# Loading the first two expert weight matrices in two column halves in place of four quarters

## The diff under test

W1 and W2 are loaded in two parts of 1024 columns, issued after fc = 7 and 15, in place of four of 512 after fc = 3, 7, 11 and 15. TensorE waits for them at fc = 0 and 8. W3 keeps its two parts.

```diff
@@ -37,7 +37,7 @@
     "d_l a_ln a_rs a_nb d_xn p_t st_x0 st_x1 p_r d_r st_k0 st_k1 p_v st_v0 st_v1 "
     "pj0 pj1 p_lk p_lv d_lk p_lat p_s a_e d_m p_av a_n d_n d_rc d_at "
     "p_o d_x2 a_ln2 a_rs2 d_l2 st_x20 st_x21 st_x22 st_x23 st_xg st_xg1 p_t2 p_g d_rt a_ez d_wp p_p d_sl d_rb d_pq d_hp p_it d_it d_ix "
-    "ld_w0 ld_w1 ld_w2 ld_w3 ld_v0 ld_v1 "
+    "ld_w0 ld_w1 ld_v0 ld_v1 "
     "ld_g0 ld_g1 ld_g2 ld_g3 ld_g4 ld_g5 ld_g6 ld_g7 p_xt "
     "p_uv a_su d_h p_y a_y p_yt st_y0 st_y1 st_y2 st_y3 "
     "d_cb st_o st_o0"
@@ -314,7 +314,7 @@
             if i == 3 and g == 0:
                 more.append((0.3, 0.6, [("GX", 0, k) for k in range(8)]))
             if i == 3 and g == 3:
-                more.append((0.0, 0.01, [("WL", 0, x) for x in range(6)]))
+                more.append((0.0, 0.01, [("WL", 0, x) for x in range(4)]))
                 for k in range(8):
                     more.append((0.6 + 0.04 * k, 1.0, [("XT", 0, k)]))
                 more.append((0.96, 1.0, [("XO", x) for x in (13, 14, 15)]))
@@ -387,8 +387,8 @@
                     yield ("YT", p - 1, fc // 2) + pj.one()
                 elif fc % 4 == 3 and part == 1:
                     yield ("YT", 15, fc // 4) + pj.one()
-                if h == 1 and e < 7 and fc % 4 == 3:
-                    yield ("WL", e + 1, fc // 4)
+                if h == 1 and e < 7 and fc % 8 == 7:
+                    yield ("WL", e + 1, fc // 8)
                 if part == 1 and fc == 3:
                     for j in range(3):
                         yield ("CX", j)
@@ -417,7 +417,7 @@
                         if p < 14:
                             yield ("GX", p + 2, k)
                 if h == 1 and e < 7 and oc % 4 == 3:
-                    yield ("WL", e + 1, 4 + oc // 4)
+                    yield ("WL", e + 1, 2 + oc // 4)
                 if part == 1 and oc % 2 == 1:
                     yield ("CB", oc // 2)
                     yield ("CS", oc // 2)
@@ -821,16 +821,16 @@
                             for r in range(2):
                                 g_.wait_ge(S[f"st_k{r}"], 16 * 40)
                                 g_.wait_ge(S[f"st_v{r}"], 16 * 32)
-                        if part < 4:
-                            cs = slice(512 * part, 512 * (part + 1))
+                        if part < 2:
+                            cs = slice(1024 * part, 1024 * (part + 1))
                             if e:
-                                g_.wait_ge(S["p_uv"], 32 * (2 * e - 1) + 8 * (part + 1))
+                                g_.wait_ge(S["p_uv"], 32 * (2 * e - 1) + 16 * (part + 1))
                             for dst, src in ((w1_sb, w1), (w2_sb, w2)):
                                 g_.dma_start(out=dst[:, :, cs],
                                              in_=src[e].rearrange("(c p) n -> p c n", p=128)[:, :, cs]
                                              ).then_inc(S[f"ld_w{part}"], 16)
                         else:
-                            x = part - 4
+                            x = part - 2
                             cs = slice(512 * x, 512 * (x + 1))
                             if e:
                                 g_.wait_ge(S["p_y"], 16 * (2 * e - 1) + 8 * (x + 1))
@@ -1044,7 +1044,7 @@
                         for b in range(2):
                             pe.wait_ge(S[f"pj{b}"], in_place[b])
                     if h == 0 and fc % 4 == 0 and gg == 0:
-                        pe.wait_ge(S[f"ld_w{fc // 4}"], 32 * (e + 1))
+                        pe.wait_ge(S[f"ld_w{fc // 8}"], 32 * (e + 1))
                     slot_free(old, slot)
                     for kc in range(8):
                         for x, w in ((0, w1_sb), (1, w2_sb)):
```

## The computation

```python
def _L0_ffn_ref(x, Wg, W1, W2, W3):          # E = 8, TOP_K = 2, D = 1024, H = 2048
    logits = jnp.einsum('bsd,de->bse', x, Wg)
    top_vals, top_idx = jax.lax.top_k(logits, TOP_K)
    probs = jax.nn.softmax(top_vals, axis=-1)
    onehot = jax.nn.one_hot(top_idx, E, dtype=x.dtype)
    weights = jnp.einsum('bsk,bske->bse', probs, onehot)
    out = jnp.zeros_like(x)
    for e in range(E):
        u = jnp.einsum('bsd,dh->bsh', x, W1[e])
        v = jnp.einsum('bsd,dh->bsh', x, W2[e])
        h = u * jax.nn.sigmoid(u) * v
        y = jnp.einsum('bsh,hd->bsd', h, W3[e])
        out = out + y * weights[..., e][..., None]
    return out
```

## The kernel as it stood

| what | us |
|---|---|
| time, median of 3 runs | 2918.3 (2908.22 to 2987.12) |
| profiled execution, its own time | 2916.1 |
| its span on the slowest core (core 0) | 2914.6 |
| spans of the eight cores | 2853.4 to 2914.6 |
| TensorE matmul busy, core 0 | 2525.4 (87%) |
| chain that ended last: DMA, of it w_sb<-w | 13%, 6% |
| W1, W2 loads after issue, median to landing (64 of 1024 KB) | 27.6 |
| W3 loads after issue, median to landing (16 of 2048 KB) | 50.7 |

### Its profile

The page is one execution under the profiler, slowest core; times in us unless marked ns, Lnnn a source line. Parts: engine busy times, 40 slices in busy tenths (PEclk is TensorE's granted clock), DMA queues, the critical chain, the costliest instruction groups (busy, mean ns, idle before and its releaser), DMA issues.

```text
span 2914.6 us, 69430 instructions; the slowest of 8 cores (2853.4 to 2914.6 us)
## 1 busy us (share of the span) xinstructions
PE 2525.4 (87%) x24086; PEld 1525.9 (52%) x24118; DVE 1429.3 (49%) x2616; ACT 1777.5 (61%) x2686; POOL 422.9 (15%) x521
## 2 busy tenths in 40 slices
PE   3577798999999999999999999888889898898881
PEld 1343344444434334333333332378888798888881
DVE  4456565755446544344433321355554565555655
ACT  2355545887767787776888889644444454454541
POOL 1111111111011000002100010022113121231213
PEclk9798899999999999999999999989999999999995
DMA  7566744556444446334433359409797897988959
GB/s 166 117 174 173 207 157 153 170 161 227 124 145 150 152 140 202 116 104 132 118 99 105 99 119 196 113 30 168 132 179 127 141 173 130 181 134 143 181 133 314
DMA packets 251261, 436.06 MB, mean 150 GB/s; under 512 B 26150, under 2 KB 147110, under 8 KB 250928
## 3 DMA queue, kind: packets, MB, share of 16 engines
q0 software_dynamic: 149648, 200.84, 36.3%
q1 hardware_dynamic: 101280, 230.79, 26.7%
HBM read 449.82 MB, written 116.39 MB: 194 GB/s over the span
## 4 chain that ended last, share of the span: by engine, by line
PE 68%; DMA 13%; issue 6%; ACT 6%; DVE 5%; SPq 1%; another core or an unknown queue 1%; POOL 1%; DVEq 0%; ACTq 0%; POOLq 0%
PE pAV L977 16%; PE pS L956 11%; PE PJ L919 8%; PE pS L1051 8%; PE PJ L927 8%; DMA w_sb<-w 6%; PE pS L1065 4%; PE pAV L1051 4%; ACT probs L1148 3%; PE pAV L1065 3%; DMA xs<-xt 2%; PE PJ L987 2%; PE PJ L1030 2%; PE PJ L1075 1%; DVE st L1225 1%
## 5 line engine op out<-in xcount | busy, mean ns | idle before, releaser
L1148 ACT ACTIVATE probs<-pS 128x1024 bf16<-128x1024 f32 (+3 forms) x1280 | 1071.8, 906 | 302.4 <-PE pS L956 294.1
L977 PE MATMUL pAV<-probs,vr 128*128 128x512 bf16 (+3 forms) x2560 | 675.2, 351 | 12.7 <-DVE probs L1281 10.5
L956 PE MATMUL pS<-qT,kr 64*128 64x512 bf16 (+3 forms) x2560 | 455.7, 353 | 19.2 <-ACT probs L1148 17.3
L1051 PE MATMUL pS<-xT,w_sb 128*128 128x0 bf16 x5632 | 363.9, 221 | 33.6 <-issue 23.3
L956 PEld LDWEIGHTS pS<-qT,kr 64*128 64x128 bf16 x2560 | 132.7, 93 | 486.3 <-issue 474.6
L1245 DVE TENSOR_TENSOR tt<-PJ,tab 128x1024 bf16<-128x1024 f32 x160 | 194.9, 1219 | 335.0 <-PE PJ L919 324.0
L1051 PEld LDWEIGHTS pS<-xT,w_sb 128*128 128x128 bf16 x5632 | 329.2, 98 | 42.4 <-issue 39.0
L1179 ACT ACTIVATE su<-pS 128x512 bf16<-128x512 f32 x330 | 197.0, 597 | 179.5 <-PE pS L1051 162.3
L919 PE MATMUL PJ<-xnT,wk_sb 128*128 128x512 bf16 x1024 | 255.7, 396 | 55.2 <-DVE xto L1263 30.3
L977 PEld LDWEIGHTS pAV<-probs,vr 128*128 128x128 bf16 x2560 | 172.3, 98 | 243.0 <-issue 190.2
L1464 DVE TENSOR_TENSOR hT<-su,pS 128x512 bf16<-128x512 bf16 x330 | 226.6, 687 | 146.4 <-ACT su L1179 141.7
(11 more groups left out here) (153 smaller groups left out, 2398.7 us busy)
## 6 DMA issues: line engine op xcount, KB each, us to landing
w_sb<-w POOLq DMA_DIRECT2D x64, 1024.0 KB, 27.6
vr<-v_scr SPq DMA_DIRECT2D x160, 384.0 KB, 4.6
kr<-k_scr SPq DMA_DIRECT2D x160, 256.0 KB, 3.7
xs<-xt SPq DMA_DIRECT2D x64, 512.0 KB, 5.0
w_sb<-w POOLq DMA_DIRECT2D x16, 2048.0 KB, 50.7
y_scr<-ysb SPq DMA_DIRECT2D x128, 256.0 KB, 7.4
v_scr<-vext POOLq DMA_DIRECT2D x64, 384.0 KB, 3.8
k_scr<-kab POOLq DMA_DIRECT2D x64, 256.0 KB, 3.1
```

Source lines behind the costliest of these rows:

```text
L956: m = pe.matmul(pS[n % 2][:, hh, off:512], kr[c % NKV][hs, ks], qt[hs, pr % 2, off:512])
L977: m = pe.matmul(pAV[:, hh, off:512], vr[c % NKV][:, s % 8, 64 * hh:64 * hh + 128], probs[n % 4][:, hh, off:512], start=False, stop=(s == 1 ...
L1051: m = pe.matmul(pUV[slot][:, x, :].shape_from_register(sr[gg]), w[:, kc, 128 * fc:128 * (fc + 1)], xT[:, kc, 512 * gg:512 * (gg + 1)].shap ...
L1148: a_.activation(probs[n % 4][:, :, off:512], pS[n % 2][:, :, off:512], AF.Exp, scale=SCALE).then_inc(S["a_e"], 1)
```

## Expected

The prediction took the expert stage to be bound by weight loads: 8.2 us later issue minus 5 us saved by longer packets, about 3.2 us for each of seven experts, +22 us, 2940 us; range 2895 to 2980 us.

## On the chip

The kernel now needs 1.2% more time.

| what | before | after |
|---|---|---|
| median, us | 2920.8 (4 runs) | 2946.7 (4 runs, 2938.0 to 2953.1) |
| ratio to before, 95% interval | | 1.0116 (1.0080 to 1.0153) |
| profiled execution, its own time, us | 2916.1 | 2952.2 |
| its span and slowest core | 2914.6, core 0 | 2950.6, core 6 |

The change makes the kernel 1.2% slower by the ratio, some 34 us; the two medians lie 26 us apart.

The account below looks back on a forecast made before the run.

Parts of the forecast that it names:

- The delay: Expert stage, first issue of each reload: 8.2 us later, moving the end of loading, 7 x 8.2 = 57 us.
- The saving by longer packets: Expert stage, W1 and W2 loads: 20 ns saved for each of 256 pairs on each engine, 5 us an expert.
- The sum: Expert stage: 8.2 - 5 = about 3.2 us for each of seven experts, +22 us, giving 2940 us.
- The strongest case for a time that is not slower: Weight loads: a 2 KB packet costs 175 ns, saving 13 us an expert, about 2887 us; faster had chance 0.12.
- No other wait is expected to grow much: TensorE's waits in the expert stage: the halves should land ahead of their first use; no size given.
- the loads set the pace: Expert stage: loads, not multiplications, bound the 122.4 us period, about 19 us dead time plus some 103 us saturated loading.

## Looking back

### Why the prediction was right, and where it was not

The prediction was a small slowdown within 2%, 2940 us; measured were 2946.7 us, 1.16% over before by the ratio.

**The main cause.** The change costs time because the first part of an expert's weights is issued about 8 us later, while the DMA engines have little else to do: in such a gap of core 6 (2198 to 2226 us, after the change) all queues together kept them about 12% busy. One expert's weights take most of one expert's time to load (95.8 of 116.0 us before), so the period of a reload is the loading plus the gap in which no weights can be issued, because the buffers are still being read. The gap grew from 20.2 to 28.1 us, and on core 6 TensorE waited 49.8 us for weights in place of 15.4. With four quarters as before and only the first quarter issued 8 us later, the kernel took 2969 and 2971 us in its two clean runs, against 2906 us for the kernel before on that chip; with the first issue left early and only the last two quarters joined into one half it took 2898 us. So the late issue causes the loss, and the larger part does not.

**The delay** was put at 8.2 us an expert, by the distance between the issues of the first two quarters. By that much the gap was to grow; it grew by 7.9 us over all cores. This step held.

**The saving by longer packets** was put at 5 us an expert: 20 ns for each pair of short packets joined into a long one, from 112 ns for 1 KB and 205 ns for 2 KB in another stage. This term was mis-sized. The loading shrank by 3.0 us over all cores and by 1.8 on the six other than 0 and 1; against the kernel with only the first quarter late, which starts as late as the change but has short packets alone, it shrank by 2.3 (95.1 to 92.8). The packet prices were about right: over all reloads 1 KB took 117.0 ns before and 2 KB 213.0 after, 21 ns less than two short ones. What failed was to take all of that packet time as loading time. Packet times overlap (in 2100 to 2140 us of core 2 before, those of the software queue alone make 103.5% of the time of the 16 engines), and why only a part of the saving reached the loading is not settled.

The sum thus becomes 7.9 - 3.0 = 4.9 us for each of seven reloads, 34 us, in place of 3.2 and 22. Measured were 26 us between the medians, 34 by the ratio and 36 between the profiled executions. With the saving as measured, 1.8 to 3.0 us, the prediction's own sum would have given 2955 to 2963 us, further from the 2946.7 us than its 2940: the direction was earned, and how near the number came is in part luck. The strongest case for a time that is not slower, a 2 KB packet at 175 ns, did not come about.

The Trainium skill, page "DMA: Bandwidth & Descriptors", section "Anatomy of one DMA — SWDGE (gpsimd) path", gives one DMA a fixed cost of about 2.0 us beside its bytes. Paid one after the other, the four DMAs spared in a reload would by this figure of the Trainium skill give back an estimated 8 us, as much as the delay takes. Here they do not add up so: with further loads waiting behind, four DMAs fewer and 4096 packets fewer gave 3.0 us together.

**"No other wait is expected to grow much"**, because both halves should land ahead of their first use, was wrong. On core 6 TensorE waited 35.4 us for the second half, in the middle of the first multiplication, a wait that the kernel before did not have. The step left out that a delay of the whole queue shows up at the first part that is not yet there: in one reload the second half lands 63 us after the first issue (2101.62 to 2164.95) and TensorE wants it after about 56 (its last work before that wait ends at 2158). It did not change the forecast time, because this wait takes the place of a wait for the third matrix. With the second half split again, so that TensorE waits for a quarter there, the wait at the first multiplication vanished, the waits for the third matrix rose to 59.5 us, and the kernel was 1.7% slower than before, not faster.

**The slowest core** was not spoken of in the prediction. Before, cores 0 and 1 had the longest periods from one reload to the next (120.0 and 119.3 us, of them 100.1 and 98.7 loading) and the other six 113.6 to 116.3; after, all eight stand between 119.6 and 123.0. Core 0, from which the prediction read its rows, hardly changed (120.2 after), and cores 2 to 7 grew by 5 to 7 us. The waits of TensorE for weights say the same: before 43.0 and 38.9 us on cores 0 and 1 and only 9.7 to 15.7 on the other six, after 44.0 to 55.6 on all eight. So that the loads set the pace, which the prediction read from core 0, held only just on six of the eight cores. Why cores 0 and 1 loaded more slowly in the one profiled execution of before is not settled.

### What to carry to other kernels

When a stage is paced by loads into buffers that are still being read, the first issue of a reload counts most: here a first issue 8.2 us later made the gap 7.9 us longer, and no later part made up for it. So make the first part small and early (a first part smaller than a quarter was not tried); parts behind it, where the queue already has a backlog, may be large, as the 2898 us with a half at the end show. And before a new wait is taken for the cause of a loss, split it away: if the same microseconds come back at the next load, it only shows where the queue's end was noticed.

### What the hardware showed that was not expected

On core 6, after the wait of 6.9 us for the second half, TensorE ran at a granted clock of 0.50 (1.2 of 2.4 GHz) for the next 4.1 us and at 0.99 in the 16 us after that. The columns are the stretch and its length, the busy us of PE, PEld, DVE, ACT and POOL with their counts, the granted clock, the DMA share and GB/s; then the first matmuls after the wait, from the timeline of PE:

```profile
2157.60:2164.90 7.30, 0.47 (x9) 0.30 (x6) 1.88 (x3) 0.60 (x1) 0.00 (x0) 0.84 1.03 203
2164.90:2169.00 4.10, 4.05 (x38) 4.08 (x39) 0.69 (x1) 0.80 (x2) 0.00 (x0) 0.50 1.15 190
2169.00:2185.00 16.00, 14.62 (x250) 14.45 (x249) 10.95 (x17) 8.16 (x14) 0.00 (x0) 0.99 1.07 174
```

```profile
2164.95 1.84 PE L1051 MATMUL pS<-xT,w_sb 128*128 128x0 bf16 x16 [6.88 <-DMA w_sb<-w]
...
2171.19 0.99 PE L1051 MATMUL pAV<-xT,w_sb 128*128 128x0 bf16 x15
```

Sixteen matmuls took 1.84 us behind the wait, fifteen 0.99 us a little later. Over six periods of core 6 the same 10756 matmuls were busy 643.6 us after the change and 634.4 before. That is about 1.5 us of TensorE an expert, and it goes with the longer waits and not with their place: with one half first and then two quarters, where all 59.5 us of waits stand at the third matrix, the same matmuls were busy 643.9 us on core 6, and with two quarters first and then one half, with 14.5 us of waits, 631.5. How much of it reaches the end of the kernel was not tried.
